# Normalising the first image ahead of the block constants, and staging the expert weights step by step

**Profile.** One profiled execution on the slowest core, in us unless ns is written; L12 is line 12 of the kernel. 1 busy time (PEld: TensorE's weight loads), 2 busy tenths in 40 slices (PEclk: granted clock), 3 DMA queues, 4 the chain that ended last, 5 costly groups with the idle time before them and its releaser, 6 DMA issues.

```text
span 783.5 us, 20812 instructions
## 1 busy us (share of the span) xinstructions
PE 630.5 (80%) x6748; PEld 496.7 (63%) x6748; DVE 578.3 (74%) x1772; ACT 495.3 (63%) x954; POOL 480.8 (61%) x488
## 2 busy tenths in 40 slices
PE   0156788788779998878778999997999999999533
PEld 0034455555556555545547888987999999999433
DVE  3346689999998789979865867885566666666767
ACT  0215687777777777767757878766777777777000
POOL 5000007666666676576774577777777777777750
PEclk9999999999998799999979999999999999999655
DMA  7843334455555454545236443555555444547998
GB/s 207 206 136 92 107 116 134 148 145 170 166 169 154 145 158 145 151 123 152 87 87 99 80 85 81 99 97 118 114 97 103 99 97 92 95 97 196 279 345 278
DMA packets 137297, 108.71 MB, mean 139 GB/s; under 512 B 98451, under 2 KB 119447, under 8 KB 137202
## 3 DMA queue, kind: packets, MB, share of 16 engines
q1 hardware_dynamic: 120290, 75.00, 39.0%
q0 software_dynamic: 13888, 26.03, 12.4%
q10 hardware_dynamic: 3024, 6.43, 2.3%
HBM read 45.26 MB, written 42.85 MB: 112 GB/s over the span
## 4 chain that ended last, share of the span: by engine, by line
POOL 23%; DVE 22%; PE 19%; issue 14%; DMA 9%; ACT 7%; SPq 4%; DVEq 0%; POOLq 0%; ACTq 0%
POOL expert_rows L568 16%; POOL dispatched_rows L558 7%; PE pair_d L822 5%; DMA out<-seen_g 4%; DVE st L1150 3%; PE pair_a L624 3%; ACT p_area L908 3%; DMA conv_planes<-conv_y 2%; PE pair_c L805 2%; PE pair_b L805 2%; DMA conv_y<-conv_planes 2%; DMA expert_rows<-conv_y,dest 1%; DVE p_area L1274 1%; DVE p_area L1204 1%; PE pair_c L708 1%
## 5 line engine op out<-in xcount | busy, mean ns | idle before, releaser
L558 POOL DMA_INDIRECT dispatched_rows<-p_area,pos x224 | 217.5, 971 | 105.1 <-issue 73.4
L568 POOL DMA_INDIRECT expert_rows<-conv_y,dest x210 | 227.4, 1083 | 77.3 <-issue 61.9
L822 PE MATMUL pair_d<-w,xb_x 128*128 x2520 | 170.9, 222 | 0.1
L1007 ACT ACTIVATE xb_x<-seen_g 128x512 f16<-128x512 f32 x210 | 121.0, 625 | 59.7 <-PE pair_d L822 58.4
L822 PEld LDWEIGHTS pair_d<-w,xb_x 128*128 128x128 f16 x2520 | 154.5, 99 | 2.6 <-issue 0.2
L1448 DVE TENSOR_TENSOR xb_x<-seen_g,xb_x 128x512 f16<-128x512 f32 x210 | 135.6, 687 | 19.3 <-ACT xb_x L1007 19.1
L1464 DVE TENSOR_TENSOR conv_y<-pair_d,share 128x256 f32<-128x256 f32 x105 | 44.4, 423 | 66.9 <-PE pair_d L822 65.2
L624 PE MATMUL pair_a<-conv_y,p_area 128*32 128x392 f16 x1152 | 66.3, 373 | 23.7 <-DMA conv_y<-conv_planes 17.4
L542 POOL TENSOR_TENSOR conv_y<-conv_y 128x784 f16<-128x784 f32 x16 | 26.0, 1625 | 92.6 <-ACT conv_y L889 92.4
L805 PE MATMUL pair_b<-xrt,w 128*128 128x256 f16 x636 | 79.3, 275 | 0.8 <-DMA xrt<-dispatched_rows 0.8
L805 PE MATMUL pair_c<-xrt,w 128*128 128x256 f16 x624 | 79.2, 278 | 0.0
(11 more groups left out here) (235 smaller groups left out, 1109.2 us busy)
## 6 DMA issues: line engine op xcount, KB each, us to landing
conv_y<-conv_planes SPq DMA_DIRECT2D x64, 225.0 KB, 3.9
xb_x<-in_x SPq DMA_DIRECT2D x32, 392.0 KB, 4.6
p_area<-expert_rows SPq DMA_DIRECT2D x12, 784.0 KB, 16.8
conv_planes<-conv_y SPq DMA_DIRECT2D x32, 225.0 KB, 3.4
t_all<-p_area SPq DMA_DIRECT2D x16, 392.0 KB, 3.1
out<-seen_g ACTq DMA_DIRECT2D x16, 392.0 KB, 8.4
t_all<-in_L_ffn_W SPq DMA_DIRECT2D x16, 256.0 KB, 5.8
dispatched_rows<-p_area,pos POOLq DMA_INDIRECT x224
```

The lines of the kernel that those rows point to most:

```text
L558: pool.indirect_dma_start(xs, bass.IndirectOffsetOnAxis(ap=pos[:, u, t, k:k + 1].bitcast(U32), axis=0), rows[:, u, t, :].bitcast(U32), Non ...
L568: pool.indirect_dma_start(ys, bass.IndirectOffsetOnAxis(ap=dest[:, place, slot, s:s + 1].bitcast(U32), axis=0), y[:, t % STORE_DEEP, s, :] ...
L822: last = T.matmul(dst, ghl[:, t % 2, gp, f * TILE + s * P:f * TILE + (s + 1) * P], w2[:, wp, bass.ds(w0 + f * P, P)], start=False, stop=(f ...
L1007: A.activation(ghl[:, t % 2, 0, h * 2 * TILE:(h + 1) * 2 * TILE], half_of(g, t, h), ACT.Copy).then_inc(S["g_hi_ready"], 1)
```

**Starting point.**

| what | value |
|---|---|
| median of 3 runs | 786.23 us (778.46 to 787.6) |
| the profiled execution, its own time | 785.51 us |
| its span | 783.5 us |
| mean granted TensorE clock | 0.932 of full |
| PE busy | 630.5 us (80%) |
| DVE busy | 578.3 us (74%) |
| ACT busy | 495.3 us (63%) |
| POOL busy | 480.8 us (61%) |
| 100 to 200 us: DVE, PE, ACT busy | 94.27, 82.66, 76.09 us of 100 |
| 42.5 to 72 us: DVE, PE, ACT busy | 16.06, 19.82, 10.24 us of 29.5 |

**Computes.**

```python
x = x + conv_block(group_norm(x))          # depthwise 3x3 (+bias, BN, relu, prune) then 1x1 (+bias, BN, relu, prune)
t = to_tokens(x)                           # 16 x 784 tokens x 128
n = ln(t)
sq, sk, sv = (n @ Wq.T >= 0.25), (n @ Wk.T >= 0.25), (n @ Wv.T >= 0.3)
t = t + (causal_masked(sq @ sk.T) > 0.1) @ sv      # per image
n = ln(t)
w, idx = softmax_of_top2(n @ Wr)           # Wr: 128 x 8
for e in range(8):                         # W1[e]: 128 x 512, W2[e]: 512 x 128
    t = t + gate[:, e] * (gelu(n @ W1[e] + b1[e]) @ W2[e] + b2[e])
out = from_tokens(t)
```

**Modification.** The SyncE queue loads x, the depthwise taps, the second image and the small weights, and then goes straight to the planes of image 0. The expert weights of a step are issued at the end of the step before: experts 0 and 1 for step 2, 2 and 3 for step 3, 4 and 5 for step 4, 6 for step 5, 7 for step 6. The padding rows are stored at the end of step 3. GpSimd makes the group average matrix first. Normalising image 0 waits for five constants and its own load; batch norm scales, turned weights and taps follow it in step 0. ScalarE issues all ten channel parameters and runs one small Sqrt ahead. The means of the weights go into `pair_d`, behind `h2_ready`, instead of `pair_b`; the low halves are made behind `add_block` instead of ahead of it.

```diff
--- before.py
+++ after.py
@@ -74,17 +74,18 @@
 LATE_TABLES_AT = 26
 LATE_PARTS = 6
 PADS_AT = 44
-POOL_CONSTS = 31
-W_LOADS = 20
+POOL_CONSTS, FIRST_CONSTS = 31, 5
+W_LOADS = 16
 GELU_HALF = FC // 2
-WEIGHTS_FROM, WEIGHTS_TO = 1, E + 1
+WEIGHTS_AT = {2: (0, 1), 3: (2, 3), 4: (4, 5), 5: (6,), 6: (7,)}
+SPARE_AT = 3
 CHANNEL_PARAMETERS = ("dw_b", "pw_b", "bn1_g", "bn1_b", "bn1_m", "bn1_v", "bn2_g", "bn2_b", "bn2_m", "bn2_v")
 GN = 2 * NT
 LOGITS = NT * P
 NORMS = 2 * NT + 1
 STEPS = IMAGES + 3
 OVER_FIRST = (IMAGES * L - 2 * E * HID) // L
-assert (OVER_FIRST + 1) * L <= IMAGES * L - 2 * E * HID + HID and OVER_FIRST + 4 < 10
+assert max(WEIGHTS_AT) < OVER_FIRST + 3 < 10
 LOOP_FROM, LOOP_TO = 10, IMAGES - 2
 SUM_PARTS = 7
 DVE_STEPS = {"x": 4, "norm": 7, "z": 16}
@@ -113,6 +114,7 @@
         ident16 = sb("ident16", [P, P], F16)
         group_avg = sb("group_avg", [P, P], F32)
         before = sb("before", [P, P], BF16)
+        table_warm = sb("table_warm", [P, 1], F32)
         ones = sb("ones", [P, P], BF16)
         causal = sb("causal", [P, TT], BF16)
         w_t = sb("w_t", [P, 4, P], F32)
@@ -227,7 +229,7 @@
         o = seen_g[:, 0:2 * SUM_DEEP * L].bitcast(F32).rearrange("p (u l) -> p u l", u=SUM_DEEP)
 
         S = {n: sem(n) for n in (
-            "w_loaded", "pool_const", "w_turned", "w_copied", "consts_ready", "bn_var", "bn_root",
+            "w_loaded", "dw_loaded", "pool_const", "w_turned", "w_copied", "consts_ready", "bn_var", "bn_root",
             "dve_taps", "taps_ready", "dve_set", "b2_split", "b2_moved",
             "x_loaded_0", "x_loaded_1", "again_0", "again_1", "gstat_ready", "gmean_ready", "gvar_ready", "xn_ready", "xhi_ready", "xlo_ready", "high_out", "plane_out", "stacked_0", "stacked_1", "tile_gate", "plane_gate", "conv_ready",
             "h1_ready", "pwm_ready", "pw_ready", "h2_ready", "x1_ready",
@@ -293,8 +295,8 @@
             for k in range(LOOP_TO, end):
                 body(Step(k, k // 2, k % 2))
 
-        def with_weights(step):
-            return isinstance(step.k, int) and WEIGHTS_FROM <= step.k < WEIGHTS_TO
+        def weights_of(step):
+            return WEIGHTS_AT.get(step.k, ()) if isinstance(step.k, int) else ()
 
         def table(engine, entries, t, count, most):
 
@@ -319,30 +321,31 @@
         def _(sp):
             sp.dma_start(xb[:, 0, :], x_img[0]).then_inc(S["x_loaded_0"], 16)
             with nc.allow_non_contiguous_dma(reason="small parameters"):
+                for s in range(PARTS):
+                    rows_of_part = slice(s * GROUP_CHANNELS, (s + 1) * GROUP_CHANNELS)
+                    sp.dma_start(dw_w[rows_of_part, :, :], a["L0_conv_dw_w"].rearrange("(g p) k h w -> p g (k h w)", p=GROUP_CHANNELS)).then_inc(S["dw_loaded"], 16)
+                sp.dma_start(xb[:, 1, :], x_img[1]).then_inc(S["x_loaded_1"], 16)
                 for n, name in enumerate(("L1_attn_Wq", "L1_attn_Wk", "L1_attn_Wv")):
                     sp.dma_start(w_raw[:, n, :], a[name]).then_inc(S["w_loaded"], 16)
                 sp.dma_start(w_raw[:, 3, :], a["L0_conv_pw_w"].rearrange("o c h w -> o (c h w)")).then_inc(S["w_loaded"], 16)
-                for s in range(PARTS):
-                    rows_of_part = slice(s * GROUP_CHANNELS, (s + 1) * GROUP_CHANNELS)
-                    sp.dma_start(dw_w[rows_of_part, :, :], a["L0_conv_dw_w"].rearrange("(g p) k h w -> p g (k h w)", p=GROUP_CHANNELS)).then_inc(S["w_loaded"], 16)
-                for n, name in list(enumerate(CHANNEL_PARAMETERS))[:5]:
-                    sp.dma_start(chan[:, n:n + 1], a["L0_conv_" + name].rearrange("(c k) -> c k", k=1)).then_inc(S["w_loaded"], 16)
                 sp.dma_start(wr[:, :], a["L1_ffn_Wr"]).then_inc(S["w_loaded"], 16)
                 sp.dma_start(b2_raw[:, :], a["L1_ffn_b2"].rearrange("(k e) d -> k (e d)", k=1)).then_inc(S["w_loaded"], 16)
-            sp.dma_start(xb[:, 1, :], x_img[1]).then_inc(S["x_loaded_1"], 16)
             sp.dma_start(x1[:, 0, :], x_img[0]).then_inc(S["again_0"], 16)
             sp.dma_start(x1[:, 1, :], x_img[1]).then_inc(S["again_1"], 16)
 
-            for e in range(E):
-                sp.dma_start(staged[:, 0, e, :], a["L1_ffn_W1"][e]).then_inc(S["stage_loaded"], 16)
-                sp.dma_start(staged[:, 1, e, :].rearrange("p (f d) -> p f d", f=FC),
-                             a["L1_ffn_W2"][e].rearrange("(f p) d -> p f d", p=P)).then_inc(S["stage_loaded"], 16)
-
-            sp.wait_ge(S["pad_ready"], 3)
+            def stage_weights(n):
+
+                sp.dma_start(staged[:, 0, n, :], a["L1_ffn_W1"][n]).then_inc(S["stage_loaded"], 16)
+                sp.dma_start(staged[:, 1, n, :].rearrange("p (f d) -> p f d", f=FC),
+                             a["L1_ffn_W2"][n].rearrange("(f p) d -> p f d", p=P)).then_inc(S["stage_loaded"], 16)
+
             spare = TILES - LEAST_TILES + 1
-            for n in range(spare):
-                r0 = E * REGION + n * TILE
-                sp.dma_start(xs[r0:r0 + TILE, :].rearrange("(s p) c -> p s c", p=P), pad_rows[:, :, :].bitcast(U32)).then_inc(S["padded"], 16)
+
+            def pad_spare_tiles():
+                sp.wait_ge(S["pad_ready"], 3)
+                for n in range(spare):
+                    r0 = E * REGION + n * TILE
+                    sp.dma_start(xs[r0:r0 + TILE, :].rearrange("(s p) c -> p s c", p=P), pad_rows[:, :, :].bitcast(U32)).then_inc(S["padded"], 16)
 
             def gate(name, value):
 
@@ -376,8 +379,7 @@
 
             def body(step):
                 j = step.j
-                if with_weights(step):
-                    n = step.k - WEIGHTS_FROM
+                for n in weights_of(step):
                     sp.wait_ge(S["w_mean"], n + 1)
                     sp.dma_start(staged[P - 1:P, 0, n, :], a["L1_ffn_b1"][n:n + 1]).then_inc(S["b1_loaded"], 16)
                 if step.image(0):
@@ -387,8 +389,6 @@
                     i, _, u = step.image(3)
                     sp.wait_ge(S["t2_ready"], i + 1)
                     if isinstance(i, int) and i == OVER_FIRST:
-                        sp.wait_ge(S["w_lo_ready"], 2)
-                    if isinstance(i, int) and i == OVER_FIRST + 1:
                         sp.wait_ge(S["w_lo_ready"], 2 * E)
                     sp.dma_start(t2_all[:, bass.ds(i * L, L)], t2[:, u, :]).then_inc(S[f"t2_kept_{u}"], 16)
 
@@ -402,6 +402,11 @@
                     i, _, u = step.image(0)
                     sp.wait_ge(S["xn_ready"], i + 1)
                     sp.dma_start(xb[:, u, :], x_img[bass.ds(i + 2, 1)].rearrange("a c l -> c (a l)")).then_inc(S[f"x_loaded_{u}"], 16)
+                if isinstance(step.k, int):
+                    for n in WEIGHTS_AT.get(step.k + 1, ()):
+                        stage_weights(n)
+                    if step.k == SPARE_AT:
+                        pad_spare_tiles()
 
             steps(sp, body, STEPS - 1)
             sp.wait_ge(S["b2_split"], 2)
@@ -483,23 +488,29 @@
             def settle():
                 pool.wait_ge(S["pool_const"], done[0])
 
+            ga = group_avg[:].rearrange("p (g r) -> p g r", r=GROUP)
+            const(G.memset(group_avg[:], 1.0 / GROUP))
+            const(G.memset(st[:], 0.0))
+            const(G.memset(var[:], 1.0))
+            settle()
+            const(G.affine_select(out=ga, in_=ga, compare_op=ALU.is_ge, fill=0.0, base=0, pattern=[[-GROUP, P // GROUP], [0, GROUP]], channel_multiplier=1))
+            settle()
+            const(G.affine_select(out=ga, in_=ga, compare_op=ALU.is_ge, fill=0.0, base=GROUP - 1, pattern=[[GROUP, P // GROUP], [0, GROUP]], channel_multiplier=-1))
+            assert done[0] == FIRST_CONSTS, done
+            const(G.memset(plane[:, :, :], 0.0))
             const(G.memset(ident[:], 0.0))
             const(G.memset(upto[:], 1.0))
             const(G.memset(region_step[:], float(REGION)))
             const(G.memset(ident16[:], 0.0))
-            const(G.memset(group_avg[:], 1.0 / GROUP))
             const(G.memset(before[:], 1.0))
             const(G.memset(causal[:], 1.0))
             const(G.memset(ones[:], 1.0))
             const(G.memset(avg_all[:], 1.0 / P))
-            const(G.memset(plane[:, :, :], 0.0))
             const(G.memset(two_rows[:], 1.0))
             const(G.memset(below_qk[:], -BELOW_QK))
             const(G.memset(b2[:], 0.0))
             const(G.memset(chosen[:], 0.0))
             const(G.memset(xf[:], 1.0))
-            const(G.memset(st[:], 0.0))
-            const(G.memset(var[:], 1.0))
             const(G.iota(base[:], [[REGION, E]], base=0, channel_multiplier=0, allow_small_or_imprecise_dtypes=True))
             const(G.iota(descend[:], [[-1, E]], base=E, channel_multiplier=0, allow_small_or_imprecise_dtypes=True))
             const(G.iota(token[:], [[1, NT]], base=0, channel_multiplier=NT, allow_small_or_imprecise_dtypes=True))
@@ -507,13 +518,10 @@
             const(G.affine_select(out=ident[:], in_=ident[:], compare_op=ALU.not_equal, fill=1.0, base=0, pattern=[[-1, P]], channel_multiplier=1))
```

(142 more changed lines are left out.)

**Estimate beforehand.** The start was taken as bound by a chain ending with the first convolution at 42.52 us, with a VectorE-busy pipeline behind it. Terms: -17.7 + 9 - 6 = -14.7 us, giving 772 us, between 763 and 781.

**Outcome.** Slower: a run takes 3.6% more time than it did.

The changed kernel takes 812.92 us (median of 10 runs, 808.26 to 818.36) against 786.6 us of the kernel before: 1.036 times as long, 95% interval 1.032 to 1.040. The profiled execution took 812.85 us, its span is 811.0 us, and the granted TensorE clock is 0.894 of full instead of 0.932.

What follows compares the result with a forecast made beforehand.

Steps and rivals of the forecast that it cites:

- The chain at the start: Start up to the first convolution: it begins at about 25 us instead of 42.52, 17.7 us earlier.
- The lead should reach the end: Everything behind the start: the 17.7 us lead lasts to the end, less what the weights cost in their new places.
- The weights' new places: Expert weights in the steps: 9 us lost in steps 2 to 4, 6 us given back later.
- VectorE's 94%: From 100 us on: a pipeline with VectorE at 94%, so the early lead should reach the end.
- The wait for the weights: Step 2: the means wait about 3 us for 1 MB issued just before, image 2's group mean behind them.
- The way in which the time could end on the other side: Steps 2 to 4: doubled weights and late staging loads stall 6 us each, ending near 788 us; slower by over 2%: 0.03.
- The low halves behind add_block: VectorE, steps 3 and 4: low halves (1.28 us per expert) join the token statistics path; 3 us counted in each step.
- What was to be given back: Steps 7 and 8 without weights, about 2 us each; means not waiting for the queries' spikes, some 2 us in all.

**Why the prediction was wrong.**

The prediction was 772 us (763 to 781), a gain; the kernel took 812.92 us instead of 786.6, a loss of 26 us.

**The main cause.** The change issues the loads of a step's expert weights at the end of the step before, in SyncE's queue behind the stores and stacking of that step's planes, and TensorE waits for them at the head of the next step, ahead of the group mean. The next planes can't be made without the group mean, so the load closes a ring with the planes: store, stack, load, means, group mean, normalise, store. TensorE waited 3.7, 7.3, 10.6, 9.0 and 7.4 us for the load in steps 2 to 6, 38.0 us together (us in total, times, longest):

```profile
PE pair_d L622 <- DMA t_all<-in_L_ffn_W: 38.0, 5, 10.6
```

Those steps took 28 to 35 us, where the kernel before takes 21 to 25. With only the issue moved one step earlier the changed kernel took 784.1 us, 28.8 less. With only the staging put into the kernel before, that took 843.7 us, 57 more. So the late loads explain all of the measured loss and more; the head of the change gave some of it back.

**The chain at the start: right.** The prediction was that with the queue free and image 0 normalised first, the first convolution starts at about 25 us, from 42.52; it starts at 23.69. The term was 17.7 us and is 18.8.

**"The lead should reach the end": right for the head, and tested.** With the head alone (weights of one expert a step, their loads in time, means and low halves where they were) the kernel took 766.6 us, ratio 0.9762 (0.9693 to 0.9831). The weights' new places were priced at 3 us net (9 lost, 6 given back); the changed kernel lies 46 us above this one. The lead of 16.3 us at the second image's planes is 19.0 at the eighth's (176.32 - 157.28). VectorE's 94%, from which this was argued, is the figure of 100 to 200 us alone; from 400 to 450 us it is busy for 31.7 of 50 us. The lead lasted through that stretch too.

**The wait for the weights: the step that failed.** It was said that in step 2 the means wait about 3 us for the load that was issued just before. They waited 3.7. But the loads of steps 3 to 6 stand in the same place, and were given no wait at all. The trace of the kernel before showed one wait for the loads, 10.6 us ahead of the first mean at 27.51 us, and none later, as all of them had landed by then; but it showed what would make it: a step's last transfer was issued some 8 us behind its first plane store (96.58 us behind 88.23), and a 256 KB load landed 5.8 us after its issue (median, in the early burst). Put between the planes and the group mean, these lie in the ring. In the changed kernel the loads landed 15.0, 15.4, 17.1, 16.5 and 15.1 us behind the first plane store of the step, much alike. In step 2 TensorE was free for the means only 11.3 us behind that store, in steps 3 to 6 already after 6.5 to 8.1, so there the waits were two to three times as long. The way in which the time could end on the other side was named, 788 us by stalls of 6 us in each of steps 2 to 4; steps 5 and 6 were left out of it, and the steps in fact lengthened by 3 to 13 us each.

**The low halves behind add_block: right in kind, too small.** The low halves of the weights were put at 1.28 us an expert, in steps 3 and 4 only, as a part of 6 us. Moved back ahead of add_block (with the loads in time) they gave 11.0 us, 784.1 to 773.1. Most of it lies in the intervals to images 3 and 4, which fell from 27.4 and 27.3 us to 22.8 and 22.2. In the second of them VectorE has a wait of 2.16 us for the pointwise convolution, and the 2.4 us of low halves nearly fit into it. The rest of the gain came with a granted clock that rose from 0.74 and 0.81 to 0.93 and 1.00; which of the two came first isn't shown.

**What was to be given back: seen in part.** 6 us were counted, about 2 each for steps 7 and 8, which carry no weights any more, and 2 for means that no longer wait for the queries' spikes. The three intervals in which these two steps lie (to images 7, 8 and 9) took 21.60, 20.75 and 20.80 us, against 22.16, 22.09 and 22.06 before: 3.2 us together, of 4. The other 2 us rest on the place of the means in the fourth PSUM pair, `pair_d`, and that place brought a wait of its own, as is shown below.

**The clock is no rival for the main cause.** With the staging alone in the kernel before, the last step with a load took 34.7 us at a granted clock of 0.80, and the next one 22.0 us at 0.84: the wait sets most of the length, not the clock. Granted clock in the changed kernel is 0.70 to 0.85 in the long steps and 1.00 in the next; in the kernel before it is 1.00 from 80 to 200 us. The clock adds to the wait: the means' matmuls took 1,059 ns each right behind it, at a granted clock of 0.50 (1.2 of 2.4 GHz), and 592 ns once the load came in time. In step 5 of the changed kernel the token transposes and router logits behind the means took 4.2 us at 0.50, in step 4 2.3 us at 1.00. The Trainium skill, in TensorE: Matmul & The Clock Gate, section HAM oscillation, describes a loop whose tiles each wait for a DMA and in which TensorE falls back to its lower clock at every tile. The steps here have this shape, and their low-clock stretches went in part with the wait: from 50 to 200 us the granted clock is 0.79 in the changed kernel and 0.85 with the loads in time.

**The place of the means in the fourth PSUM pair: a cost that was left out.** With the loads in time and the low halves back, the kernel (773.1 us) needs 144.1 us from image 1 to 7, the head alone 133.4. The difference lies nearly whole between images 4 and 6 (window, length, busy time and instructions of PE, PEld, DVE, ACT, POOL, then granted clock, DMA share, GB/s):

```profile
91.10:119.63 28.53, 22.19 (x166) 15.03 (x166) 22.44 (x80) 17.62 (x35) 16.88 (x15) 0.82 0.46 138
119.63:146.02 26.39, 21.39 (x154) 13.87 (x158) 20.06 (x76) 16.49 (x32) 15.05 (x15) 0.81 0.44 129
```

The head alone takes 22.3 us for each of the two, like the kernel before. The two traces part at the head of step 5. First the kernel with the means in `pair_d`, then the head alone, with the means in `pair_b` (start and duration in us; in brackets the engine's idle time before the row and what ended it):

```profile
103.90 1.74 PE L735 MATMUL pair_d<-ident,p_area 128*112 128x128 f32 x7 [3.58 <-DVE t_all L1311]
108.12 1.49 DVE L1182 BATCH_NORM_STATS2 st<-pair_d 112x6 f32<-112x128 f32 x7 [3.82 <-PE pair_d L739]
```

```profile
100.27 0.95 PE L733 MATMUL pair_d<-ident,p_area 128*112 128x128 f32 x7
102.56 1.49 DVE L1180 BATCH_NORM_STATS2 st<-pair_d 112x6 f32<-112x128 f32 x7 [0.21 <-PE pair_d L737]
```

The transposes of the tokens to be routed write `pair_d`. With the means there too, they wait until VectorE has centred the weights, which it does behind x1 of the step before. TensorE stands still for 3.6 us, then does transposes and logits in 4.2 us at a granted clock of 0.50 instead of 2.3 us at 1.00, and VectorE, which has its next work from them, stands still for 3.8 us instead of 0.2. In step 6 the wait is 3.0 us. With the means in `pair_b` it isn't there.

**What stays open.** The two kernels differ in the number of experts a step too, and no run changed the place of the means alone. But the interval from image 5 to 6 is long with one expert (26.4 us), and that from 3 to 4 isn't with two (22.2 us), so a second expert alone doesn't make a step long. How much of the 10.4 us is the wait and how much the clock that fell with it wasn't separated.

**What to carry to other kernels.**

A load that is issued "one step ahead" is only ahead if nothing between its issue and its use depends on it: follow its queue backwards (what must be through before it is issued) and its consumer forwards (what stands behind the wait on the same in-order engine). If both ends lie in the loop that sets the step, every step can pay for the load: 3.7 to 10.6 us of waiting a step here, and issuing the loads one step earlier was worth 28.8 us. Look at every buffer that a moved piece of work now shares: in `pair_d` the means held up another matmul group by 3.6 us. Give each part of a combined change its own sum: the head of this one was worth 20 us by itself.

**What was not expected of the hardware.**

- The same 128x512 f32 matmul took 592 ns in a kernel whose load was in time, and 1,059 ns (median of 16) right behind a wait of 4 to 11 us for the load, at a granted clock of 0.50: late weights cost the wait, and then 1.8 times the mean.
- Sixteen weight loads issued at once put 8.9 us on the next image's planes (32.35 against 23.49 us), but 3 us or less on the time of the kernel; the same loads spread over the steps in the wrong place cost 28.8.
- Two steps stayed long (26.4 and 28.5 us instead of 22.3) at a granted clock of about 0.8 even without a wait for a load: one shared PSUM buffer held TensorE for 3.0 and 3.6 us, and the work behind it ran at half clock (0.50) for 4.2 us in the first of them.
